# Two block quantizations and a weight preparation cut into pieces, one bias moved to ScalarE, in a new order of steps

**Profiler page.** The page is one execution under the profiler, slowest core; times in us unless marked ns, Lnnn a source line. Parts: engine busy times, 40 slices in busy tenths (PEclk is TensorE's granted clock), DMA queues, the critical chain, the costliest instruction groups (busy, mean ns, idle before and its releaser), DMA issues.

```text
span 2308.4 us, 46090 instructions
## 1 busy us (share of the span) xinstructions
PE 2156.4 (93%) x17062; PEld 1684.7 (73%) x17062; DVE 1724.3 (75%) x4863; ACT 1345.9 (58%) x3317; POOL 449.3 (19%) x514
## 2 busy tenths in 40 slices
PE   6999888989999999998999999998799999999997
PEld 4667887888888888877987878885565656666665
DVE  7897999997367777665467887888857667676677
ACT  4677878778544444434633436446576676676652
POOL 3220010000011111021147661012222122112200
PEclk9999999999999999998998999999899999999999
DMA  9300300000300000012211100311000000000000
GB/s 329 105 2 2 115 2 2 2 2 1 103 18 10 10 15 10 10 37 71 84 53 33 51 2 2 108 33 45 1 1 1 5 3 3 6 3 3 3 5 12
DMA packets 53560, 75.29 MB, mean 33 GB/s; under 512 B 4983, under 2 KB 46089, under 8 KB 52441
## 3 DMA queue, kind: packets, MB, share of 16 engines
q1 hardware_dynamic: 48440, 58.96, 7.8%
q0 software_dynamic: 4896, 13.38, 1.8%
HBM read 45.58 MB, written 26.74 MB: 31 GB/s over the span
## 4 chain that ended last, share of the span: by engine, by line
PE 58%; DVE 18%; ACT 8%; issue 3%; POOL 1%; DMA 0%; SPq 0%; DVEq 0%; ACTq 0%; POOLq 0%
PE pb L1067 5%; PE pb L1039 4%; ACT workA L1577 3%; PE pb L916 3%; PE pb L1177 3%; PE pb L1047 3%; PE pb L1249 2%; PE pb L1059 2%; PE pb L1288 2%; PE pb L1271 2%; PE pb L1241 2%; PE pb L1272 2%; PE pb L1211 2%; PE pb L1011 2%; PE pb L1230 2%
## 5 line engine op out<-in xcount | busy, mean ns | idle before, releaser
L2356 POOL TENSOR_TENSOR sm<-sm,neghalf 128x1 f32<-128x1 f32 x128 | 75.0, 586 | 866.7 <-DVE sm L1656 866.6
L1447 ACT ACTIVATE workA<-workA 128x128 f32<-128x128 f32 x256 | 99.5, 390 | 166.9 <-DVE workA L1972 166.9
L1420 ACT ACTIVATE areaB<-i128h,workB 128x128 f16<-128x128 f16 x512 | 156.3, 392 | 13.7 <-DVE workB L1925 13.3
L916 PE MATMUL pb<-workA 32*128 32x128 f16 (+2 forms) x2048 | 123.3, 256 | 16.0 <-DVE workA L1800 7.4
L1377 ACT ACTIVATE areaA<-pb 128x512 f32<-128x512 f32 x192 | 105.5, 599 | 52.4 <-PE pb L916 38.1
L995 PE MATMUL pb<-areaB 128*128 128x128 f32 x1024 | 129.7, 285 | 1.1 <-ACT workB L1410 1.1
L916 PEld LDWEIGHTS pb<-workA 32*128 32x128 f16 (+2 forms) x2048 | 93.0, 144 | 51.0 <-issue 28.5
L995 PEld LDWEIGHTS pb<-areaB 128*128 128x128 f32 x1024 | 124.3, 200 | 1.9 <-ACT workB L1410 1.2
L1039 PE MATMUL pb<-xT,areaA 128*128 128x128 f32 x1024 | 124.7, 275 | 0.0
L1067 PE MATMUL pb<-areaA,workA 128*128 128x256 f32 x512 | 124.2, 386 | 0.6 <-DVE workA L1984 0.6
L1249 PE MATMUL pb<-areaA,workA 128*128 128x256 f32 x512 | 123.2, 383 | 1.0 <-DVE x L1671 0.8
(11 more groups left out here) (415 smaller groups left out, 5829.3 us busy)
## 6 DMA issues: line engine op xcount, KB each, us to landing
rows_in<-areaB SPq DMA_DIRECT2D x7, 2048.0 KB, 17.7
areaA<-rows_in SPq DMA_DIRECT2D x38, 128.0 KB, 2.0
rows_out<-areaA POOLq DMA_DIRECT2D x38, 128.0 KB, 2.0
areaA<-in_L_xattn_Wo SPq DMA_DIRECT2D x2, 2048.0 KB, 16.2
areaB<-in_edT SPq DMA_DIRECT2D x1, 2048.0 KB, 12.8
areaB<-in_L_ffn_e_up SPq DMA_DIRECT2D x1, 2048.0 KB, 18.1
areaA<-in_wq1T SPq DMA_DIRECT2D x1, 2048.0 KB, 7.8
areaA<-in_L_xattn_Wq SPq DMA_DIRECT2D x1, 2048.0 KB, 7.8
```

The lines of the kernel that those rows point to most:

```text
L916: m = eng.matmul(p[i][:, j * 128:(j + 1) * 128], one, two, start=True, stop=True)
L1420: m = eng.activation(u.far[:, g], i128h[:, :], ACT.Square, bias=u.at[b % 2][:, 8 * c + g:8 * c + g + 1])
L1447: m = eng.activation(u.P[i][:, h], u.P[i][:, h], ACT.Exp, accum_out=u.den[i][:, h:h + 1], bias=u.nm[i][:, h:h + 1])
```

**Timings so far.**

- median of 3 runs: 2307.42 us (2305.47 to 2312.64)
- profiled execution, its own time: 2310.2 us
- span of the profile: 2308.4 us
- TensorE matmul busy: 2156.4 us, 93%
- VectorE busy: 1724.3 us, 75%
- ScalarE busy: 1345.9 us, 58%
- GpSimd busy: 449.3 us, 19%

**Task.**

```python
# L1 ffn, shared expert
su = (xt @ Wsu + bsu)
sg = silu(su @ Wsg + bsg) * su
out = out + sg @ Wsd + bsd
# L2 xattn (third attention): layer norms over each head of 16 of
q = _ln((x @ Wq + bq).reshape(b, s1, H, HD), qn_w, qn_b)
k = _ln(kv[..., :HD], kn_w, kn_b)
# L3 ffn (last)
def _mx_dequant(t):
    blocks = t.reshape(rows, feat // 32, 32)
    scales = maximum(max(abs(blocks), -1) / 448, 1e-30)
    q = (blocks / scales[..., None]).astype(float8_e4m3fn).astype(float32)
    return (q * scales[..., None]).reshape(rows, feat)
mx_linear = lambda x2d, w: _mx_dequant(x2d) @ _mx_dequant(w).T
h = silu(mx_linear(x2d, gate_w)) * mx_linear(x2d, up_w)
out = mx_linear(h, down_w)
```

**Change tried.**

`mp` becomes three steps on VectorE: `ma` (largest of each block, scale, reciprocal, scaled values), `mb` (the step of the last kept bit) and `mp` (rounding by adding and subtracting it, and scaling back). `qh` becomes `ha`, `hb` and `qh` in the same way; the operations are the same. `cw` becomes four parts. The shared expert's first bias is added by ScalarE, in two activations a block, and no longer by VectorE. The lists are new in parts of nearly every stage after the first; only the line of VectorE's list with the weight quantization is shown, where K, L, M are `ma`, `mb`, `mp` and F, G, H are `ha`, `hb`, `qh` after the change, I is `mp` and F is `qh` before it.

```diff
-    9: (("up", 1, "TV"), ("ga", 1, "TAV"), ("dn", 1, "TV"), ("gt", 1, "G"), ("cmb", 1, "V")),
+    9: (("up", 1, "TA"), ("ga", 1, "TAV"), ("dn", 1, "TV"), ("gt", 1, "G"), ("cmb", 1, "V")),
...
-    7: (("lnA", 1, "VG"), ("lnB", 1, "V"), ("qa", 1, "V"), ("xT", 1, "TA"), ("gu", 2, "TAV"), ("qh", 1, "V"),
+    7: (("lnA", 1, "VG"), ("lnB", 1, "V"), ("qa", 1, "V"), ("xT", 1, "TA"), ("gu", 2, "TAV"), ("ha", 1, "V"), ("hb", 1, "V"),
+        ("qh", 1, "V"),
...
-    4: (("init", 1, "G"), ("cw", 1, "V")),
+    4: (("init", 1, "G"), ("cw", 4, "V")),
...
-    7: (("mp", 6, "VTA"),),
+    7: (("ma", 6, "V"), ("mb", 6, "V"), ("mp", 6, "VTA")),
...
-        "FGFEbEoooFGFaehGfbhekfelfheefkfalhebefIkfelhIkIklfhlIokooohAlhIkIBlhaCkeblfhekfelfhooooeaefbkflhekflhekflhklheooooaf"
...
+        "ehGfbhekfelfhefkalhebefKkfLlheaMkfelhkfKlLhMebkfeolooohAKfLMkKlhLMkeKlkfhLlMohoooKkLlhMBkealfhCkeblfhefkelfhooooeaef"
...
             def shared(step, b, c):
-                if step == "ga":
+                if step == "up":
+                    a.wait_ge(S["small_in"], small_all)
+                    a.wait_ge(*full(9, "u", b))
+                    if b >= 2:
+                        a.wait_ge(*full(9, "ga", b - 2))
+                        a.wait_ge(S["m_sg"], b - 1)
+                    p = bank(9, "u", b)
+                    for m_ in range(2):
+                        m = eng.activation(u9.uT[b % 2][:, m_], p[:, m_ * 128:(m_ + 1) * 128], ACT.Identity,
+                                           bias=bu[:, 0, 14 + m_:15 + m_])
+                    m.then_inc(freed(9, "u", b)[0], 1)
+                elif step == "ga":
...
-                    centre(w.wq.rearrange("p k n -> p (k n)"), 32)
-                    centre(w.wk, 16)
-                    centre(w.wd[:, 0:256], 16)
-                    centre(w.bqk, 32)
-                    v.settle()
+                    if c == 0:
+                        centre(w.wq.rearrange("p k n -> p (k n)"), 32)
+                    elif c == 1:
+                        centre(w.wk, 16)
+                        centre(w.wd[:, 0:256], 16)
+                    elif c == 2:
+                        centre(w.bqk, 32)
+                    else:
+                        v.settle()
...
-                if step == "up":
-                    v.wait_ge(S["small_in"], small_all)
...
-                    eng.tensor_tensor(u.uT[b % 2], bank(9, "u", b)[:, 0:256].rearrange("p (m n) -> p m n", m=2),
-                                      bc(bu[:, 0, 14:16], 2, [128, 2, 128]), ALU.add).then_inc(freed(9, "u", b)[0], 1)
-                elif step == "ga":
+                if step == "ga":
...
-            def quant(src, dst, n, sem, tm, sc):
+            def by_largest(src, dst, n, sc):
...
+            def last_place(dst, tm):
...
+            def rounded(dst, n, sem, tm, sc):
...
-                if step == "mp":
+                if step == "ma":
...
-                    quant(w7.raw[:, c * 1024:(c + 1) * 1024], u.q[c % 2], 1024, S["x_pq"], u.tm, u.sc)
+                    by_largest(w7.raw[:, c * 1024:(c + 1) * 1024], u.q[c % 2], 1024, u.sc)
+                elif step == "mb":
+                    last_place(u.q[c % 2], u.tm)
+                elif step == "mp":
+                    rounded(u.q[c % 2], 1024, S["x_pq"], u.tm, u.sc)
...
-                elif step == "qh":
+                elif step == "ha":
...
-                    quant(u.h[b % 2], u.h[b % 2], 1024, S["x_qh"], u.tm, u.sc)
+                    by_largest(u.h[b % 2], u.h[b % 2], 1024, u.sc)
+                elif step == "hb":
+                    last_place(u.h[b % 2], u.tm)
+                elif step == "qh":
+                    rounded(u.h[b % 2], 1024, S["x_qh"], u.tm, u.sc)
```

More of the change, by code:

```diff
@@ L76 @@
         "nphckprhlsghrldhslnnhcnnnljpknnnhldphljnnnlnglhnnnnphckprhlsghrldhslnnhcnnnljpknnnhldphljnnnlnglhnnnnhprkpshlgnhrlns"
-        "hlnjnnhlkpnnhnlCphnlrnnhlsnklnpnDlnnCFplnnrEslnnDplnnCnnDpFEFrEsFCNFDNFCNEFNFFDPECNNFFNFFDNNFECPNNFFNDNPECNNFFNFNPcN"
-        "FFDFECNNFFNDcNPECNNFNPcNFFFFDNNFECNNPFFFDNNFECNNPFFFDNNFECFNPNFFDFECNNFFNPDNNFECNNPNFFFFDNNFECNNPFFFDNNFEkNNkPkFkFkF"
-        "kNNFkNPkNFlFlFlNNFlNPlNFlFlNlNdPeddeegdhgcehiigdheigdheigdhCeDigdhFeGiHgdheigcdheigdhCeDigdhFeGiHgdheigcdheigdhCeDig"
+        "hlnjnnhlkpnnhnlCphnlrnnhlsnnlkpnnnDplFrlnnEslnnCnlnpDnnFpCFrEsFDFFECNDNFENFNFFNPCNDNFENFFNkFNkPCcNDNEkFFNkPCcNDNFEkN"
@@ L80 @@
+        "FNkNkPCcFFFDNNFECNNPFFFDNNFECNNPFFFDNNFECNNPFFFDNNFECFNNPFFDFECNNFNPNFFDNNFECNNPFFFDNNFECNNPFFFDNNFECNNPFFFDNNFENNkP"
+        "lFlFlFlNNFlNPlNFFlFlNNFNPNFFdNeNddeegPhgdheiigcdheigdheigdhCeDigdhFeGiHgdheigcdheigdhCeDigdhFeGiHgdheigcdheigdhCeDig"
         "dhFeGiHgdheigcdheigdhCeDigdhFeGiHgdheigcdheigdhCeDigdhFeGiHgdheigcdheigdhCeDigdhFeGiHgdheigcdheigdhCeDigdhFeGiHgdhei"
         "gcdheigdhCeDigdhFeGiHgdheigcdheigdhCeDigdhFeGiHgdheigcdheigdhCeDigdhFeGiHgdheigcdheigdhCeDigdhFeGiHgdheigcdheigdhCeD"
-        "igdhFeGiHgdheigcdheigdhCeDigdhFeGiHgdheigdheigdhCeDigdhFeGiHgdheigdheigdhCeDigdhFeGiHgMhgNhiiOMMNNMONOCMDONMMOFNGNHO"
@@ L83 @@
[L83 to L90, removed]
@@ L91 @@
-        "HEojgmdinikogkjmgjnmdinkoDcdEjogmGidknHEojgmdinikogkjmgjnmdinkoDcdEjogmGidknHEojgmdinikogkjmgjnmdinkoDcdEjogmGidknHE"
-        "ojgmdinikogkjmgjnmdinkoDcdEjogmGidknHEojgmdinikogkjmgjnmoinkDoEEmGiDnkHEEomGiDnkoHEEmGDnHoEEGDHEEGHGH"),
+        "igdhFeGiHgdheigcdheigdhCeDigdhFeGiHgdheigdheigdhCeDigdhFeGiHgdheigdheigdhCeDigdhFeGiHgMhgNhiiOMMNNMONOCMDONMMNFGHHJO"
+        "NbbcbcbbddceebcdcbdebcecbdObdececbdObdececbddbecedbcedbcdebccdbebccdbebcdbecedbdececbddbceebcdcbdebcdbecedbdececbddb"
+        "ceebcdcbdebcdbecedbdececbddceecddeMeNdMdeNeOOMMNNMONOMONcMMidcNidNOOMONhOjjchljmdocomjoodcqqlimdoosmthooqjihjqlcjsmt"
@@ new lines @@
+        "oomcjoohiljcmdoomcjdoolqqcmioomshoqdojthjcqdijlsqqmtjoomlqohomioomcjoohijqsdcjltmsjtoolmqqoomidcmoooohHqHHHHdjcqijdl"
+        "sqmthoosmtjoohidjqqljmdsmtoojoohiljmhocomCjqoodijlsqqmtjoomshCqljoohtjmiloomCjqoomijmCqlqsECoooomCqqmooEECEGEooEEtGs"
+        "qqGtEEsqqtEsEtGsEtGCEEGCEEGCEEGCEEGCEEGCEEGCEEpGCEEpGCEEpGEEGcdgGigjdgkdgjdmjpinkjpcddmginkjgdcpdjmpinpkiookjojgmdgn"
+        "mdinkoMgMojmdinkgjodminkioMgMkcmnjdogminMkogminkgMomjdinkiogjmdknjgojdmcdinkjojgmdinkgjomdinkiojkgmdcngomjdinkDdoEjg"
@@ L93 @@
+        "mdinkgEojmdinkiogcdkjmgjnmdinkojDoEgmIidknJEojgmdinkiogkjmgjnmdinkoDcdEjogmIidknJEojgmdinkiogkjmgjnmdinkoDcdEjogmIid"
+        "knJEojgmdinkiogkjmgjnmdinkoDcdEjogmIidknJEojgmdinkiogkjmgjnmdinkoDcdEjogmIidknJEojgmdinkiogkjmgjnmdinkoDcdEjogmIidkn"
+        "JEojgmdinkiogkjmgjnmdinkoDcdEjogmIidknJEojgmdinkiogkjmgjnmdinkoDcdEjogmIidknJEojgmdinkiogkjmgjnmdinkoDcdEjogmIidknJE"
+        "ojgmdinkiogkjmgjnmdinkoDcdEjogmIidknJEojgmdinkiogkjmgjnmoinkDoEEmIiDnkoEEmJinkoDIEEmJnDoEEIDIJEEJIJIJ"),
     "V": (
@@ L95 @@
         "iseiqifiiaeqiibgiiqiifqiisaiibgiiseiqifiiaeqiibgiiqiifqiisaiibgiiseiqifiiaeqiibgiiqiifqiisaiibgiiseiqifiieqiigiiiqif"
-        "qiisgiisiiiiqiiAqiiBiisqABqsGHqAIqJKMNMNsMBGANMOHBONIOAJKMNMONMBGHIJKOOANMPaONMNMbiiiBGHmOOANMNMIJKOOPNMNMONMBGONMHI"
-        "PJKOOANMNMONMBNMGHIaPJKOONMbGAHNMOONMBNOMaIONJKMPAbONMONMNMBGHIaPNJKMOObGHNMOONMANMNBIJKMPGHOOINMOONMANMNJKMBPGHIOOJ"
-        "KNMOOANMNMBGHIPNMJKOOAGNMOONMHNOMBIJPONKMNMOAONMNMBGHIPNMJKOONMOONMGNMNMHIPJKOONMOONMGNMNMHIJKPOONMOONMNMPNMOONMOONM"
@@ L99 @@
-        "NMPNOOOOPefeefhafehbfhefheiAfBiiiheDfEFheGHfheafbheiAfBiiiheDfEFheGHfheafbheiAfBiiiheDfEFheGHfheafbheiAfBiiiheDfEFhe"
+        "qiisgiisiiiiqiiAqiiBiisqqsGAqHBIqAJsKMNMNMBGHAIONOMNJKMNOOMNMBONMGHIAONJKMNOOMNmOMNMPaONBGHbIiiiAJKMNOOMNMPaNMBbGOHI"
+        "AJKOONMNMONMPaNMNBbGHIJKMOOAPaBGNOOMNMAHNMNBbIJKMPOOGHNOOMNMAINMNJKMPBGHOOINOOMNMAJKNMNMBGPHIOOJKNOOMNMANMNMBGHIJKOO"
+        "PAGNOOMNMNMHBIJOONKMNOOMNMPAGNMNMHBIJKOOPNOOMNMAGNMNMHBIJKOOPNOOMNMGNMNMHIJKOOPNOOMNMNMNMGHIJKPOONOOMNMNMPNMOONOOMNM"
@@ L100 @@
+        "NMPNOOOeOfeeffPhhefabhefheiAfBiiiheDfEFheGHfheafbheiAfBiiiheDfEFheGHfheafbheiAfBiiiheDfEFheGHfheafbheiAfBiiiheDfEFhe"
         "GHfheafbheiAfBiiiheDfEFheGHfheafbheiAfBiiiheDfEFheGHfheafbheiAfBiiiheDfEFheGHfheafbheiAfBiiiheDfEFheGHfheafbheiAfBii"
         "iheDfEFheGHfheafbheiAfBiiiheDfEFheGHfheafbheiAfBiiiheDfEFheGHfheafbheiAfBiiiheDfEFheGHfhefheiAfBiiiheDfEFheGHfhefhei"
-        "AfBiiiheDfEFheGHfhefheiAfBiiiheDfEFheGHfMhNhiAOMMNNMOBNOMDvENMMOFOGNHNJaacMOOdNcadOcadccadccadcadcdaadccdaacdcdcaadc"
@@ L103 @@
[L103 to L106, removed]
@@ L107 @@
-        "FGFEbEoooFGFaehGfbhekfelfheefkfalhebefIkfelhIkIklfhlIokooohAlhIkIBlhaCkeblfhekfelfhooooeaefbkflhekflhekflhklheooooaf"
-        "bekflhekflhekflhklheooooafbekflAhBCEefeklhEFkfelhkfaelhfbekoooolAfBCEhkelhHEFkfelhkflhekfoooolAhBCEaebfkelhHEFkfelhk"
-        "flhekfoooolAhBCEaebfkelhHEFkfelhkflhekfoooolAhBCEaebfkelhHEFkfelhkflhekfoooolAhBCEaebfkelhHEFkfelhkflhekfoooolAhBCEa"
-        "ebfkelhHEFkfelhkflhekfoooolAhBCEaebfkelhHEFkfelhkflhekfoooolAhBCEaebfkelhHEFkfelhkflhekfoooolAhBCEaebfkelhHEFkfelhkf"
@@ L111 @@
-        "lhekfoooolAhBCEefkelhHEFkfelhkflhooookABlhCEEFHkABlECEFkAHBlCEEFoHABCEEFHEEFHH"),
```

(54 more changed lines are left out.)

**Forecast.** TensorE and VectorE were taken to limit in turns, with TensorE waiting behind VectorE's long blocks. Waits and clock gave 7 + 2 + 4 + 1, less 1 for a later last stage: 13 us less, 2294 us, range 2279 to 2311.

**Effect.** Run time went down by 1.3%.

The kernel after takes 2278.47 us (median of 4, 2274.8 to 2280.36) beside 2306.99 us of the kernel before on the same chip: a ratio of 0.987, 95% interval 0.9849 to 0.9891, so 28.5 us less. The profiled execution has a span of 2278.6 us, 29.8 us less than the one before.

What follows compares the result with a forecast made beforehand.

Steps and rivals of the forecast that it cites:

- Weight quantization: Last feed-forward's weight quantization: of TensorE's 10.6 us in two waits for its end, 7 go, and 2 more with the clock held up.
- a later last stage: Start of the last stage: a little later after the change, giving 1 us back.
- The same work in smaller pieces, laid among more head groups: VectorE, apart from sixteen bias additions removed: its 50 us of quantization remain; only TensorE's waiting can go.
- Preparation and router: Shared expert's gating product: of TensorE's 9.0 us wait 4 go, as the router's chain still holds the preparation; 1 for clock.
- Nothing done to VectorE there can give much: Settled end of the kernel: TensorE is busy 48.59 us of 50, so VectorE changes can give little there.
- The rival: Pieces delay VectorE's short answers over twice as many head groups; last stage starts a quantization later, 8.3 us: 2316 us; slower 0.14.

**Why the prediction was right in direction and too small.**

The forecast was 13 us less, 2294 us in a range of 2279 to 2311; measured were 28.5 us less, 2278.47 us, just under the range. The main cause, and the largest single part, is what it named: the last feed-forward's weight quantization. By the two traces its stretch (from the last of the third feed-forward's first products to the first product of the last feed-forward) took 175.8 us instead of 188.3, 12.5 less. With the lists of that stretch put back alone (each quantization whole, all six close together, the fourth attention's eight weight products at their old places) it took 189.5 us again, and the kernel 9.3 us more than a run on the same chip that left this stretch as changed.

The step that failed is what the sum left out. It was added up over the two stretches where the long steps of VectorE lie, and the rest was put at nothing without a look at its lists, which are new too. There the first feed-forward gave 7.9 us and the tail 6.1: 14.0 of the 16.8 us that the sum lacks of the 29.8 between the traces. The waits that it did price came out close to the forecast.

- *Weight quantization, 7 us of waits plus 2 of clock, minus 1 for a later last stage: 8.* The stretch gave 12.5. TensorE's wait of 10.6 us for the end of a quantization went, and its wait for the fourth attention's probabilities grew from 2.7 to 6.1 us: 7.2 less, as forecast. Its busy time fell by 3.7 us, about 1.6 of it because 8 of 789 matmuls no longer fall into the stretch and the other 2.1 at a clock of 0.98 against 0.96: again about the forecast. The rest is chiefly a wait of 2.2 us before the fourth attention's weight products, which the new order runs earlier; the prediction did not count it, and it was not put back alone. The 1 us had the wrong sign. The last transposed weights do come 6 us later (1651.0 against 1644.9 us), but the first product of the last feed-forward starts 24.0 us earlier, 11.5 us of which it had at the start of the stretch: TensorE fills the wait with the fourth attention.
- *"The same work in smaller pieces, laid among more head groups"* took spreading and cutting for one thing. They are not. Spread as now, but with each quantization in one block, the kernel took 2299.68 us with the blocks at the middle piece, a ratio of 0.9947 to the kernel before: worse than the old close order with whole blocks (2287.6 us, 0.9889). With the blocks at the last piece it took 2296.62 us (0.9925), which is not clear of the old order by the intervals. VectorE has nearly the same work in the stretch each time, 136.7 to 138.4 us busy. What differs is what TensorE waits for: the end of a quantization when they lie close (10.6 us), the probabilities behind a block when it is spread whole in the middle (21.9 us), the block's own transposes and ScalarE beside them when it is spread whole and late, 6.1 us for the probabilities when it is spread and cut. A list made for whole blocks was not tried, nor the pieces in the old close order.
- *Preparation and router, 4 us of waits plus 1 of clock.* The stretch from the shared expert's first product to the last routed tile fell by 7.0 us, 168.4 to 161.4, and TensorE's idle time in it by 3.8, so the 4 fits, in part by luck, since cutting the preparation accounts for only some 2 of it, as what follows shows. The wait of 7.0 us for the gating product did stand behind the preparation of 6.9 us on VectorE (1032.99 to 1039.85 us; the product was done at 1041.13), and it went. But with the preparation in one block again the stretch took only some 2 us more, 164.0 us, and the kernel lost nothing that its interval shows (0.9855); with the bias on VectorE again it took 162.7 us, and the kernel was no slower (0.9832). About 2.5 of the 7.0 us are no gain: twelve matmuls of the shared expert run in the next stretch now. What brings the remaining 2 to 3 us was not isolated.
- *Left out: the first feed-forward, 7.9 us.* The prediction read the list only where the change's long steps lie. The new order also moves seven of the second attention's weight products, which need only weights, from the end of this stage into its first blocks (8.4 us of matmuls, from 288 to 340 us). There VectorE is the limit (46 to 48 us busy of 50 from 250 to 500 us before) and TensorE idles 5 to 8 us of 50. With all sixteen of these products late again the stretch took 417.7 us, against 407.8 to 410.7 with them early and 418.6 before.
- *Left out: the tail, 6.1 us.* "Nothing done to VectorE there can give much" holds for the settled blocks of the last feed-forward, 463.0 and 463.3 us, where the three pieces of the quantization of gated values stand next to each other in the list anyway. It was carried over to the last blocks behind the fourth attention's last key product (110.4 us before, 104.3 after), where that attention runs out and the order of this quantization is new. For the same 392 matmuls TensorE idled 10.1 us instead of 13.2, its wait for the quantization 0.6 us instead of 3.8, and was busy 94.2 us instead of 97.2, at a clock of 1.00 against 0.97. This is read from the two traces; the tail was not put back alone.
- *The rival, that the pieces hold up VectorE's short answers and the last stage starts a quantization later, 2316 us,* did not come: the weights were later, the stage was not.

The clock adds to what idle time costs. In the weight stretch TensorE needed 163.7 us for its 781 matmuls at a granted clock of 0.98 with 12.1 us idle, and 171.0 us for the same 781 at 0.92 with 28.0 us idle, when each quantization was whole at its middle piece. The Trainium skill, "TensorE: Matmul & The Clock Gate", Part 1, says that the throttled state is the default and that activity releases it, between 1.2 and 2.4 GHz; these rows agree in direction: more idle time, lower mean clock, longer work. Between these two the order is not strict: 0.95 with 19.5 us idle when the stretch's lists were put back, 0.96 with 20.9 in the kernel before.

**What to carry to other kernels.**

On an engine that takes its list in order, a long block costs what waits behind it, though that engine's work stays the same (199.0 us of a stretch with whole blocks, 175.8 with the same operations in pieces): cut it where another engine's short answer is due, and put that answer between the pieces. Spreading blocks without cutting them can be worse than leaving them together (2299.68 against 2287.6 us here). When a change comes with a new order, compare the lists everywhere, and look for work without inputs from the running stage that was moved under a stage in which the busiest engine idles.

**What the runs showed of the hardware.**

The same lists did not give the same lengths: the first 52 to 58 us of the span and the third attention's start (156.0 to 164.6 us in kernels with the same lists there, at a clock of 0.95 to 0.90) vary from one of these runs to the next. A gain of 3 us, as the 159.4 to 156.0 us there, says nothing from one pair of traces. By contrast the settled blocks of the last feed-forward came out at 462.9 to 463.3 us in all eight profiles, and the tail at 104.2 to 104.3 us in all seven that have the new list.
